# A one-core adaLN block with a 64-expert FFN: a deeper expert loop, another order of the first loads, and scatters that wait for landings

**Profile.** The page is one execution under the profiler, slowest core; times in us unless marked ns, Lnnn a source line. Parts: engine busy times, 40 slices in busy tenths (PEclk is TensorE's granted clock), DMA queues, the critical chain, the costliest instruction groups (busy, mean ns, idle before and its releaser), DMA issues.

```text
span 1030.5 us, 18723 instructions
## 1 busy us (share of the span) xinstructions
PE 931.2 (90%) x3566; PEld 569.7 (55%) x3567; DVE 550.3 (53%) x1405; ACT 276.6 (27%) x792; POOL 578.9 (56%) x548
## 2 busy tenths in 40 slices
PE   6999989889989955599999999999999999996787
PEld 1434534344444431477777777777777777774332
DVE  2873575866767475144444444444444444443697
ACT  2012313213031130133333333333333333332000
POOL 0413543874777577366666666666666666655900
PEclk9998999989998958799999999999999999999799
DMA  8932020011002005367676777777768776795998
GB/s 332 328 90 94 1 65 34 0 42 29 28 1 67 0 2 168 91 226 242 226 250 206 236 263 273 253 246 234 232 218 278 233 244 222 255 336 188 377 419 344
DMA packets 67205, 189.95 MB, mean 184 GB/s; under 512 B 19254, under 2 KB 19894, under 8 KB 67048
## 3 DMA queue, kind: packets, MB, share of 16 engines
q1 hardware_dynamic: 37080, 118.18, 31.2%
q0 software_dynamic: 30096, 71.43, 22.2%
HBM read 157.34 MB, written 51.49 MB: 203 GB/s over the span
## 4 chain that ended last, share of the span: by engine, by line
PE 68%; DVE 11%; issue 4%; DMA 4%; POOL 3%; DVEq 0%; ACT 0%; SPq 0%; POOLq 0%
PE bank L1494 26%; PE bank L1502 13%; PE bank L1489 7%; PE bank L1284 5%; PE bank L1329 4%; PE bank L1295 4%; POOL slot_table L536 3%; PE bank L1389 2%; DMA front<-y_rows 2%; PE bank L1509 2%; DMA front<-h_rows,gid 2%; PE bank L1353 1%; PE bank L1306 1%; PE bank L1554 1%; DVE seen L1067 1%
## 5 line engine op out<-in xcount | busy, mean ns | idle before, releaser
L1494 PE MATMUL bank<-wqkv,h2T 128*128 x1280 | 305.7, 382 | 0.0
L1494 PEld LDWEIGHTS bank<-wqkv,h2T 128*128 128x128 f32 x1280 | 231.5, 191 | 26.3
L588 POOL DMA_INDIRECT y_rows<-front,sid x160 | 163.4, 1022 | 144.8 <-issue 97.3
L578 POOL DMA_INDIRECT front<-h_rows,gid x165 | 168.6, 1022 | 64.1 <-issue 52.2
L1502 PE MATMUL bank<-wqkv,front 128*128 x320 | 166.0, 600 | 8.6 <-issue 6.5
L536 POOL DMA_INDIRECT slot_table<-pair,place x128 | 127.9, 999 | 63.2 <-issue 33.9
L748 ACT ACTIVATE h2T<-bank 128x512 f32<-128x512 f32 x161 | 96.1, 597 | 201.8 <-PE bank L1489 201.8
L1185 DVE SCALAR_TENSOR_TENSOR front<-bank,wgt,front 128x128 f32<-128x128 f32 x160 | 56.2, 351 | 166.1 <-ACT front L754 166.1
L1489 PEld LDWEIGHTS bank<-const,front 128*128 128x128 f32 x644 | 80.5, 142 | 105.8 <-issue 96.4
L1284 PE MATMUL bank<-wqkv,front 128*128 128x512 f32 x256 | 121.4, 626 | 18.9 <-DVEq L866 11.9
L1193 DVE COPY front<-bank 128x512 f32<-128x512 f32 x160 | 110.7, 692 | 46.5 <-PE bank L1502 32.8
(11 more groups left out here) (230 smaller groups left out, 918.4 us busy)
## 6 DMA issues: line engine op xcount, KB each, us to landing
wqkv<-in_experts SPq DMA_DIRECT2D x64, 768.0 KB
front<-y_rows SPq DMA_DIRECT2D x20, 768.0 KB, 9.6
wqkv<-y_rows SPq DMA_DIRECT2D x12, 768.0 KB, 12.7
front<-in_w_mod SPq DMA_DIRECT2D x6, 1024.0 KB, 11.1
x<-in_x SPq DMA_DIRECT2D x4, 1024.0 KB, 11.2
h_rows<-h SPq DMA_DIRECT2D x4, 1024.0 KB, 4.5
out_dram<-x SPq DMA_DIRECT2D x16, 256.0 KB, 10.1
rows_a<-mod_rows SPq DMA_DIRECT2D x12, 256.0 KB, 3.5
```

Of the source, the lines that this page charges most:

```text
L578: pool.indirect_dma_start(out=xg[s], out_offset=None, in_=h2_rows[:, :], in_offset=bass.IndirectOffsetOnAxis(ap=gid[:, s:s + 1], axis=0), ...
L588: pool.indirect_dma_start(out=y_rows[:, :], out_offset=bass.IndirectOffsetOnAxis(ap=sid[:, s:s + 1], axis=0), in_=yb[s % YBUFS], in_offset ...
L1494: mm = pe.matmul(bank[2 + s % 2][:, 0:GU], xT[s % 4][:, k, :], wqkv[:, bass.ds(w + k * GU, GU)], start=(k == 0), stop=(k == KC - 1))
```

**Old kernel.**

| what | value |
|---|---|
| median of three runs | 1032.63 us |
| the profiled execution: its time, its span | 1032.59 us, 1030.5 us |
| TensorE busy in the span | 931.2 us (90%) |
| VectorE, ScalarE, GpSimd busy | 550.3, 276.6, 578.9 us |
| chain that ended last: TensorE, VectorE, DMA, GpSimd | 68%, 11%, 4%, 3% |
| TensorE's idle time ahead of the first output projection, on VectorE's scaled weights | 2.10 us |
| granted TensorE clock, 0 to 64 us / 128 to 380 us / 460 to 940 us | 1.00 / 0.93 / 1.00 |

**Reference program.**

```python
mod = silu(c) @ w_mod                      # sa, ca, ga, sb, cb, gb per sequence
h = layernorm(x) * (1 + ca) + sa
Q, K, V = split(h @ W_in.T + b_in)         # rotary on Q and K, first 256 features
A = sum over tokens of (K / |K|) * V
x = x + ga * ((A * Q) @ W_out.T + b_out + h)
h = layernorm(x) * (1 + cb) + sb
top 8 of 64 experts by h @ gate_w.T, softmax weights over the 8
e-th expert: (silu(h @ gate_e) * (h @ up_e)) @ down_e    # inner width 128
x = x + gb * (sum of weight_e * expert_e(h) + sigmoid(h @ g1) * shared_expert(h))
```

**Modification.** Three things are altered. In the expert loop the turn of the gathered rows runs two tiles ahead instead of one, the turn of the gated result comes behind the gate product, the down product is two tiles behind instead of one, seven gathers are sent ahead instead of five, and weight positions pass from one round to the next in registers. In the front, the condition and x are loaded first, the first modulation weight comes in four parts, the weights of keys and values come apart, small loads come later, the turns of the first batch go to four separate banks ahead of the turned modulation, and the sum of the keys comes between the third and the fourth query product. The scatters of the third batch are sent in groups, each of which waits for the landing of those ahead of it.

```diff
-AHEAD = 5
+AHEAD = 7
...
+        s_cT = sem("s_cT")
+        s_wmod_part = [sem(f"s_wmod0_{k}") for k in range(KC)]
-        s_win = [sem("s_win_q"), sem("s_win_kv")]
+        s_win = [sem("s_win_q"), sem("s_win_k"), sem("s_win_v")]
+        FIRST_TURN = (3, 5, 6, 7)
...
@@ sync
-            sp.dma_start(cT[:, :], c_t).then_inc(s_small, 16)
-            sp.dma_start(bqc[:, :], b_col).then_inc(s_small, 16)
-            sp.dma_start(bout_r, b_out.to_broadcast([BATCH, D])).then_inc(s_small, 16)
+            sp.dma_start(cT[:, :], c_t).then_inc(s_cT, 16)
-            load_wmod(0)
             sp.dma_start(x_tiles[:, 0:TPB, :], x_view[0]).then_inc(s_x0, 16)
+            for k in range(KC):
+                sp.dma_start(wmod[0][:, k, :], w_mod[:, k, 0:D]).then_inc(s_wmod_part[k], 16)
             load_wmod(1)
             sp.dma_start(const[:, :], tables).then_inc(s_const, 16)
             load_wmod(2)
-            sp.dma_start(win[:, :, D:3 * D], w_in[:, :, D:3 * D]).then_inc(s_win[1], 16)
+            for j in range(1, 3):
+                sp.dma_start(win[:, :, j * D:(j + 1) * D], w_in[:, :, j * D:(j + 1) * D]).then_inc(s_win[j], 16)
+            sp.dma_start(bout_r, b_out.to_broadcast([BATCH, D])).then_inc(s_small, 16)
+            sp.dma_start(bqc[:, :], b_col).then_inc(s_small, 16)
@@ gpsimd
+            def landed(b, n):
+                pool.wait_ge(s_scat[b % 2], 16 * (TOPK * TPB * (b // 2) + n))
...
-                    scatter(b, 0, head)
+                    if b + 1 < LAST:
+                        scatter(b, 0, head)
+                    else:
+                        scatter(b, 0, head // 2)
+                        landed(b, head // 2)
+                        scatter(b, head // 2, head)
                 else:
-                    pool.wait_ge(s_woa, KC * b + 1)
-                    scatter(b - 1, head, head + 5)
-                    pool.wait_ge(s_shi, b)
-                    scatter(b - 1, head + 5, head + 10)
-                    pool.wait_ge(s_o, TPB * b + 2)
-                    scatter(b - 1, head + 10, head + 15)
-                    pool.wait_ge(s_o, TPB * b + 4)
-                    scatter(b - 1, head + 15, TOPK * TPB)
+                    for n in range(head, TOPK * TPB, 5):
+                        landed(b - 1, n)
+                        scatter(b - 1, n, n + 5)
                     scatter(b, 0, TOPK * TPB)
@@ scalar
-                take_x(r * ROUND + s + 1, s + 1)
+                take_x(r * ROUND + s + 2, s + 2)
                 own_pairs(r * ROUND + s, r, s)
                 silu(r * ROUND + s, s)
@@ vector
+            def take_sums(b):
                 ve.wait_ge(s_ar, b + 1)
                 if b:
                     ve.wait_ge(s_as, b)
                 ve.tensor_copy(arow[:, :], bank[7][0:1, :]).then_inc(s_arow, 1)
...
             rope_queries(0)
+            take_sums(0)
             ve.wait_ge(s_modT, 2)
             ve.tensor_copy(secondc[:, :], bank[0][:, 0:2 * KC * BATCH]).then_inc(s_modv, 1)
             weigh_w_out(0)
...
             def round_ve(r):
                 for s in range(ROUND):
                     t = r * ROUND + s
+                    tokens(t + AHEAD, (s + AHEAD) % ROUND)
+                    if not (isinstance(t, int) and t < 1):
+                        take_inter(t - 1, (s - 1) % 2)
+                    gated(t, s)
                     if not (isinstance(t, int) and t < 2):
                         take_y(t - 2, r if s >= 2 else r - 1, (s - 2) % ROUND)
-                    if not (isinstance(t, int) and t < 1):
-                        take_inter(t - 1, (s - 1) % 2)
-                    tokens(t + AHEAD, (s + AHEAD) % ROUND)
-                    gated(t, s)
@@ tensor
             modulate(0)
             modulate(1)
+            pe.wait_ge(s_const, 16)
+            for c in range(KC):
+                for i in range(TPB):
+                    if c == 0:
+                        pe.wait_ge(s_xn, i + 1)
+                    mm = pe.transpose(bank[FIRST_TURN[c]][:, i * P:(i + 1) * P], xn[:, i, c * P:(c + 1) * P], ident)
+                mm.then_inc(s_tpA, 1)
             pe.wait_ge(s_first, 1)
-            pe.wait_ge(s_const, 16)
             for m in range(2):
                 ...
             mm.then_inc(s_modT, 1)
+            modulate(2)
...
-            turn_h(0)
-            modulate(2)
             pe.wait_ge(s_win[1], 16)
-            keys_values(0)
+            keys_values(0, (0, 0))
+            pe.wait_ge(s_win[2], 16)
+            keys_values(0, *[(i, j) for i in range(TPB) for j in range(2)][1:])
             for m in range(3, NMOD):
                 modulate(m)
             pe.wait_ge(s_modr, 1)
             pe.wait_ge(s_win[0], 16)
-            queries(0)
+            queries(0, range(0, 3))
             pe.wait_ge(s_modr, 2)
+            sum_keys(0)
+            queries(0, range(3, KC))
             ...
-            sum_keys(0)
+            turn_sums(0)
             pe.wait_ge(s_modv, 2)
-            turn_h(1, range(0, 2))
-            turn_sums(0)
-            turn_h(1, range(2, KC))
+            turn_h(1)
...
             def round_pe(r):
                 again = not isinstance(r, int)
                 w, loaded = {}, {}
-                w[0], loaded[0] = expert_of(r * ROUND)
+                if again:
+                    for i in range(3):
+                        w[i - 2] = pe.snap(kept[i], min_val=0, max_val=(WSLOTS - 1) * WROW)
+                    loaded[0] = pe.snap(kept[3], min_val=16, max_val=16 * EXPERTS)
+                else:
+                    w[0], loaded[0] = expert_of(r * ROUND)
                 for s in range(ROUND):
                     t = r * ROUND + s
-                    turn(t + 1, r + (s + 1) // ROUND, (s + 1) % ROUND)
+                    turn(t + 2, r + (s + 2) // ROUND, (s + 2) % ROUND)
                     pe.wait_ge(s_w, loaded[s])
                     pe.wait_ge(s_xT, t + 1)
+                    gate_up(t, s, w[s])
+                    w[s + 1], loaded[s + 1] = expert_of(t + 1)
                     if again or t >= 1:
                         turn_inter(t - 1, (s - 1) % 2)
-                    gate_up(t, s, w[s])
-                    if again and s == 0:
-                        w[-1] = expert_of(t - 1)[0]
-                    if s + 1 < ROUND:
-                        w[s + 1], loaded[s + 1] = expert_of(t + 1)
-                    if again or t >= 1:
-                        down(t - 1, (s - 1) % 2, w[s - 1])
+                    if again or t >= 2:
+                        down(t - 2, (s - 2) % 2, w[s - 2])
+                for i in range(3):
+                    pe.reg_mov(kept[i], w[ROUND - 2 + i])
+                pe.reg_mov(kept[3], loaded[ROUND])
```

More of the change, by code:

```diff
@@ L618, in _ @@
         def _(sc):
-            sc.wait_ge(s_small, 48)
+            sc.wait_ge(s_cT, 16)
             sc.activation(silu_c[:, :], cT[:, :], ACT.Silu).then_inc(s_silu, 1)
@@ L638, in turned_h @@
                     at = c * BATCH + b
-                    sc.activation(hT[:, c, :], bank[c % 2][:, :], ACT.Identity, bias=firstc[:, at:at + 1],
+                    sc.activation(hT[:, c, :], bank[c % 2 if b else FIRST_TURN[c]][:, :], ACT.Identity, bias=firstc[:, at:at + 1],
                                   scale=firstc[:, KC * BATCH + at:KC * BATCH + at + 1]).then_inc(s_hT, 1)
@@ L655, in take_q @@
                     sc.wait_ge(s_o, TPB * b)
+                else:
+                    sc.wait_ge(s_small, 32)
                 for c in part:
@@ L772, in _ @@
             take_x(0, 0)
+            take_x(1, 1)
             sc.wait_ge(s_plan, 2)
@@ L849, in _ @@
             away_from_zero(2, modr[0][:, 0, :])
+            ve.wait_ge(s_small, 32)
             step(t0, ve.tensor_tensor(mod_t[0], bout_r, first[0], ALU.add))
@@ L904, in rope_queries @@
                 assert t.n == VQ - 1, t.n
-            def weigh_w_out(b):
-                t = Tally(s_vq, VQ * b + VQ - 1)
+            def take_sums(b):
                 ve.wait_ge(s_ar, b + 1)
@@ L912, in weigh_w_out @@
                 ve.tensor_copy(arow[:, :], bank[7][0:1, :]).then_inc(s_arow, 1)
+            def weigh_w_out(b):
+                t = Tally(s_vq, VQ * b + VQ - 1)
                 ve.wait_ge(s_as, b + 1)
@@ L1121, in _ @@
                         stats1(b + 2)
+                    take_sums(b + 1)
                     weigh_w_out(b + 1)
@@ L1221, in _ @@
                     round_ve(r)
+            take_inter(used * ROUND - 1, ROUND - 1)
             take_y(used * ROUND - 2, used - 1, ROUND - 2)
-            take_inter(used * ROUND - 1, ROUND - 1)
             take_y(used * ROUND - 1, used - 1, ROUND - 1)
@@ L1245, in modulate @@
             def modulate(m):
-                pe.wait_ge(s_wmod[m], 16)
+                if m:
+                    pe.wait_ge(s_wmod[m], 16)
                 for k in range(KC):
+                    if m == 0:
+                        pe.wait_ge(s_wmod_part[k], 16)
```

(9 more changed lines are left out.)

**Estimate beforehand.** TensorE was taken to bound the kernel, except around 370 to 425 us, where GpSimd's index scatters set the end. Terms 9.5 + 1 + 2.5 + 1.5 - 1.3 gave 13 us less, 1019.5 us, between 1012 and 1028.

**Effect.** Faster: a run takes 1.7% less time than it did.

The changed kernel takes 1015.33 us (median of four runs, 1015.22 to 1015.48), the kernel before in the same comparison 1032.37 us: a ratio of 0.9829, 95% interval 0.981 to 0.9849, 17.0 us less. Predicted were 1019.5 us, between 1012 and 1028. The page of the changed kernel: span, busy time of the engines, granted TensorE clock in 40 slices of the span (in tenths), shares of the chain that ended last, then two groups of instructions (busy, mean ns | idle before, what ended it). The mean granted clock is 0.958, against 0.959 before, so over the whole span the clock does not make the difference.

A forecast was written before the change was run, and what follows sets the result against it.

The forecast's parts named there:

- its 9.5 us: Expert loop, starts of rounds: carrying expert numbers in registers returns about 0.5 of 0.58 us at 19 boundaries, 9.5 us.
- the deeper order itself brings little: Expert loop: the deeper order gains little, since nothing is waited for in between; no size of its own.
- Filling and draining the loop: Ends of the expert loop: one more gather awaited, first gating wait and a register read saved, 1 us less together.
- The wait for the first gated result: Filling of the expert loop: this first gating wait is saved, counted within the 1 us for filling and draining.
- the key and value products start 2.5 us earlier: Front: with x first and its turns ahead of the modulation columns, these products start 2.5 us before 25.60 us.
- the sums of the keys, taken earlier: Front: they hide most of the 2.10 us wait ahead of the first output projection, 1.5 us less.
- All of the front: Front: two terms, 2.5 us from loading x first and 1.5 us from the earlier sums of the keys.
- the waits for landings: GpSimd, third batch's scatters: five waits add about 2.3 us each, so they end near 371.2 us, 1.3 us too late.
- The steady step of the loop: Expert loop: TensorE has no gap inside rounds, one tile following the next after 3.14 us.
- the late gathers: Expert loop: the few stay, as a gather is still issued behind a waiting store with a lead of three tiles.
- The slow case, 1039 us: Landings take twice as long, 12 us more on the scatter chain, and the loop's branch eats the boundary gain; slower 0.07.

**Why the prediction was right in its time and partly wrong in its reason.**

The measured cause is the expert loop: 13.9 of the 17 us are gone between its first and its last gate product. Of these 11.4 us are a gap of 0.60 us at the start of each of 19 rounds of eight tiles, which is zero after the change, because in the new order TensorE's instruction stream no longer waits for VectorE's gated result just ahead of the gate product.

1. The step that failed is what closes the gap. The prediction gave its 9.5 us to the registers, which save one of two reads of expert numbers, and held that "the deeper order itself brings little, because nothing is waited for in between". The gap was rightly found, and the reads take part in it: where only the registers were carried over and the loop kept its old depth, it shrank to 0.18 us, 8 us in 19 rounds. Waits for late gathers took part of that back, and the kernel took 1029.27 us against 1033.77 us, 4.5 us less. But something is waited for: where the loop was deep and both numbers were read again, the gap was gone all the same and the kernel took 1018.35 us, 15.4 us less, with the new front and scatters in it. So the deep order alone covers the reads, and the registers add little to it.

2. What matters in the deep order was shown by moving one wait. In the old order TensorE's stream waited for VectorE's gated result ahead of the gate product, and the result came 0.38 us before its turn was due; behind that wait the gate product and the reads had to be issued within its own 1.73 us. With one read the down product followed after 1.73 us, with the two at a round's start after 2.23 us. In the new order the result is there 2.22 us early, and the reads cost next to nothing. With that wait put ahead of the gate product again, in the deep loop with both reads, the lead was 0.38 us again, the gap came back and the kernel took 1040.18 us, against 1018.35 us without the move; some 11 us of that is the gap, the rest are slower steps inside the rounds, whose cause stays open. So two tiles of distance without the move bring nothing; whether the move would do without the added distance was not tried. The Trainium skill says in "Perfetto Trace Analysis", section "Sequencer Loop", that engine instructions are pushed into a queue while control instructions are executed by the sequencer itself; the trace agrees in the 0.27 us of idle time ahead of the down product that no engine or transfer caused.

3. Mis-sized: the gap was put at 0.58 us of which 0.5 would come back, 9.5 us; it was 0.60 us and all of it came back, 11.4 us.

4. Filling and draining the loop were forecast 1 us shorter together and are 0.3 us longer. The first gate product waits for one more gather, 1.29 us. The drain is 0.79 us longer, with one more down product in it. The first round is 1.76 us shorter, 0.96 us of it because its second step holds no down product any more (3.23 to 2.27 us), most of the rest because later steps of up to 3.49 us now take 3.14. The wait for the first gated result, 0.48 us, is gone as forecast, but the step that held it takes 4.19 us in place of 4.13: the granted clock was 0.50 (1.2 GHz, the lower of its two levels) until 4.1 us into the first gate product, and only until 2.1 us into it before.

5. That the key and value products start 2.5 us earlier with x loaded first was right: 25.60 to 23.19 us, 2.41 us in this pair of traces.

6. That the sums of the keys, taken earlier, are worth 1.5 us at the first output projection failed as put. The wait of 2.10 us is gone, but the projection starts only 1.74 us earlier, though the queries ahead of it start 3.0 us earlier: the turns of the second batch now wait 0.86 us for ScalarE's norm, and from 81.3 us on they run at a granted clock of 0.50, where it was 1.00 before. With the sums in their old place the projection even started 1.43 us sooner, yet the last scatters 2.88 us later. So the sums are worth about 2.9 us by these two traces, further on than forecast, and part of it because GpSimd's arithmetic leaves VectorE alone sooner; the times, 1019.21 against 1015.33 us, have intervals that overlap. All of the front is worth 5.09 us in this pair of traces, not 4, and 3.7 to 7.2 us over three traces with the old front and four with the new.

7. That the waits for landings end the third batch's scatters 1.3 us too late failed. Each landing wait costs 1.42 us in place of 0.30, 1.1 us and not 2.3: the landing time of 2.14 us counts from the start of the issuing instruction, whose own 0.96 us was counted once more. They end 4.04 us before the last batch's index is there. With the scatters sent in the old way the kernel took 1014.84 us, the same within the intervals.

The steady step of the loop, 3.13 us, and the late gathers stayed, as forecast (2.6 us in three waits before, 2.7 us in four after). The prediction's terms add up to 13.2 us. The 3.9 us from there to the 17.1 us between the spans are 2.7 us more from the 152 tiles behind the first round (12.18 against 9.5), 1.1 us more from the front, 1.3 us that the scatters did not cost and 0.4 us in the tail, less 1.3 us in filling and draining and 0.3 us between the scatters and the first gather. That the time came close is in part luck: the 9.5 us were booked on the registers, which alone gave 4.5, and stood in for what the order gave. The slow case, 1039 us, does not follow from its own terms, which give 1041 us (9.5 us less gained, 12 us more on the scatters).

**What to carry to other kernels.**

An engine that is always busy can still be short of lead: look how long before its use the result of the last wait ahead of a product is ready, and put a wait behind the long product rather than ahead of it, with one tile more of distance for what uses the result (the distance was not tried apart from the move). In this loop the register reads and the jump were then covered without being removed. Of two repairs of the same gap, try each alone before crediting one.

**What the runs showed of the hardware that was not expected.**

- The place of one wait in TensorE's stream was worth 22 us of 1018 in a loop whose arithmetic did not change: the gap at the rounds' starts came back, and the move also stretched the steps inside the rounds from 3.13 to about 3.22 us.
- VectorE instructions on 128 x 4 values took 0.16 us alone and 1.17 to 1.25 us beside GpSimd's 1.26 us tensor instructions. The Trainium skill, "SBUF — State Buffer", section "Who interferes with whom", says that VectorE and GpSimd share a port pair, which an instruction of VectorE needs when it has two inputs in SBUF or runs in a two-port mode, and that the one that issues first has it for its whole instruction while the other blocks; the trace agrees, each slow one starts 0.04 to 0.12 us behind an instruction of GpSimd and ends within 0.03 us of its end.
- The wait for a scatter's landing cost 1.42 us where the next scatter would otherwise follow after 0.30 us, since 0.96 of the 2.1 us to the landing pass while the issuing instruction still runs.
